# Deferring the value products, halving them, and running row maxima 16 score pairs ahead in the last attention of a two-layer transformer

### Which function is being tuned?

```python
def _L1_ffn_ref(x, Wq, Wk, Wv, Wo, g1, b1, g2, b2, Wg, W1, W2):
    xn = layer_norm(x, g1, b1)
    q = (xn @ Wq).reshape(B, S, H, dk).transpose(0, 2, 1, 3)    # H 16, dk 8; k and v alike
    scores = jnp.einsum('bhqd,bhkd->bhqk', q, k) / np.sqrt(dk)
    attn = jax.nn.softmax(scores, axis=-1)
    o = jnp.einsum('bhqk,bhkd->bhqd', attn, v)
    o = o.transpose(0, 2, 1, 3).reshape(B, S, D) @ Wo
    x = x + o
    xn2 = layer_norm(x, g2, b2)
    ...                                                         # gate, top 2 of 8 experts, their sum
    return x + moe
```

### What was edited?

- The pairs follow a table: 12 inside unit 0, 8 in each of units 1 to 3, 6 in unit 4, 8 in unit 5, 2 in unit 6, none in unit 7. The maxima of the next unit are handled in key tile 1 and not 2.
- `values` is issued in two halves of 256 queries, behind the second and the fourth score product of a key tile. The product of a unit's last key tile moves into key tile 0 of the next unit; that unit's copy follows ScalarE's exponentials of key tile 0, and the back transposes move to key tile 1.
- `back` and `row_project` claim banks of ring S instead of C0 and ring W. `row_outT` and `row_project` come one key tile later. The filler matmuls (`warm`, identity times identity) in units 4 and 5 are dropped; four each are added before the first scores of the second cross attention and before its first step.
- Small steps of the expert block move by a key tile, and VectorE's `normalise(4, 0)` moves behind unit 6's key tile 0.

```diff
+        PAIRS = [[(2, 1)] * QT] + [[(1, 1)] * QT] * 3 + [[(1, 1), (1, 1), (1, 0), (1, 0)], [(1, 1)] * QT,
+                                                         [(1, 0), (1, 0), (0, 0), (0, 0)], [(0, 0)] * QT]
...
                 scores(a, 1)
+                warm("T", 4)
...
                         if b == 1 and e == 6:
+                            warm("T", 4)
                             scores(xa[1], 0)
...
-                def values(u, kt, pv):
+                def values(u, kt, half):
                     b, g = uu[u]
-                    taken(pe, ("sst", u, kt, G4 - 1))
+                    pv, w = BANK[at[("spv", u)][0]], slice(S // 2 * half, S // 2 * (half + 1))
+                    if not half:
+                        taken(pe, ("sst", u, kt, G4 - 1))
                     for j in range(G4):
-                        last = mm(pv[STRIP * j:STRIP * (j + 1), :], VS[b][:, kt, G4 * g + j, :],
-                                  PT[:, (4 * kt + j) % NPT, :], start=(kt == 0), stop=(kt == QT - 1))
-                    last.then_inc(full(("spv", u)) if kt == QT - 1 else p_used, 1)
+                        last = mm(pv[STRIP * j:STRIP * (j + 1), w], VS[b][:, kt, G4 * g + j, :],
+                                  PT[:, 4 * kt + j, w], start=(kt == 0 and half == 0),
+                                  stop=(kt == QT - 1 and half == 1), skip_group_check=True)
+                    if half:
+                        last.then_inc(full(("spv", u)) if kt == QT - 1 else p_used, 1)
...
-                    ps = claim("A", ("sO", u))
+                    ps = claim("S", ("sO", u))
...
-                    ps = claim("W", ("sproj", b))
+                    ps = claim("S", ("sproj", b))
...
                             if j == 1:
-                                score_pair()
-                            if j == 2 and kt == 0 and u:
-                                back(u - 1)
-                            if j == 2 and kt == 1:
-                                pv = claim("A", ("spv", u))
-                            if j == 2 and kt:
-                                values(u, kt - 1, pv)
-                        if kt == 2 and u + 1 < len(uu):
+                                for _ in range(PAIRS[u][kt][0]):
+                                    score_pair()
+                                if kt == 1 and u:
+                                    back(u - 1)
+                            if j % 2 and kt == 0 and u:
+                                values(u - 1, QT - 1, j // 2)
+                            if j == 3 and kt == 1:
+                                claim("A", ("spv", u))
+                                for half in range(2):
+                                    values(u, 0, half)
+                            if j % 2 and kt >= 2:
+                                values(u, kt - 1, j // 2)
+                        if kt == 1 and u + 1 < len(uu):
                             maxima(u + 1)
-                        if u and g == 0 and kt == 1:
+                        if u and g == 0 and kt == 2:
                             row_outT(b - 1)
-                        if u and g == 0 and kt == 2:
+                        if u and g == 0 and kt == 3:
                             row_project(b - 1)
-                        if u == 0 or (b and g == 0 and kt >= 2) or (b and g == 1 and kt == 0):
+                        if u == 0:
                             warm("W", 2)
-                        score_pair()
+                        for _ in range(PAIRS[u][kt][1]):
+                            score_pair()
                         ffn1_first(u, kt)
-                    values(u, QT - 1, pv)
+                for half in range(2):
+                    values(len(uu) - 1, QT - 1, half)
                 back(len(uu) - 1)
...
                 for u in range(len(uu)):                      # ScalarE
-                    if u:
-                        back(u - 1)
                     for kt in range(QT):
...
+                        if kt == 0 and u:
+                            back(u - 1)
...
                     for kt in range(QT):                      # VectorE
-                        maxima(1)
-                        if kt == 0 and u:
+                        maxima(PAIRS[u][kt][0])
+                        if kt == 1 and u:
                             back(u - 1)
-                        maxima(1)
-                        if u and g == 0 and kt == 2:
+                        if u and g == 0 and kt == 3:
                             row_project(b - 1)
-                        if u == len(uu) - 3 and kt == 3:
-                            normalise(4, b - 1)
+                        maxima(PAIRS[u][kt][1])
+                        if u == len(uu) - 2 and kt == 0:
+                            normalise(4, 0)
```

More of the change, by code:

```diff
@@ L637, in ffn1_first @@
                 u -= len(units) - 2
-                if (u, kt) == (0, 0):
+                if (u, kt) == (0, 1):
                     xt(4, 0, "W")
-                if (u, kt) == (0, 1):
+                if (u, kt) == (0, 2):
                     gate(1, 0, "S")
@@ L991, in ffn1_first @@
                 u -= len(units) - 2
-                if (u, kt) == (0, 0):
+                if (u, kt) == (0, 1):
                     xt(4, 0)
-                if (u, kt) == (0, 2):
+                if (u, kt) == (0, 3):
                     gate(1, 0)
-                if (u, kt) == (0, 3):
                     up1(0, 0)
@@ L1393, in back @@
                     ps = filled(dve, ("sO", u))
-                    v = ps[:, :].rearrange("p (q j d) -> p q j d", q=QT, j=G4)
+                    v = ps[:, 0:S].rearrange("p (q j d) -> p q j d", q=QT, j=G4)
                     z = zs[:, u % 2, :, :]
```

### What does the profiler show before the change?

How to read it: one execution, slowest core, us unless ns; L and a number is a source line. 1 busy time by engine, 2 the same in 40 slices (tenths; PEclk the granted TensorE clock), 3 DMA queues, 4 the chain that set the end, 5 groups by cost and what they waited for, 6 DMA issues and landing times. The chain is left out here.

```text
span 414.3 us, 7211 instructions
## 1 busy us (share of the span) xinstructions
PE 381.2 (92%) x2574; PEld 224.6 (54%) x2574; DVE 276.0 (67%) x812; ACT 233.7 (56%) x672; POOL 52.0 (13%) x89
## 2 busy tenths in 40 slices
PE   6799999999999999999799978997999989999996
PEld 2456877668887654676477856242222232232644
DVE  2465887569887267636777957578888877961352
ACT  2354787557978416211567665026777775878220
POOL 2000480002000110002290200200000001010020
PEclk9999999999999999999889999999999998999999
DMA  7940000000000000000000019108300000000000
GB/s 170 270 109 0 2 2 1 2 0 2 2 2 2 0 0 2 0 2 0 3 1 2 2 38 237 31 2 231 74 2 1 3 3 0 1 2 0 2 26 27
DMA packets 14659, 13.01 MB, mean 31 GB/s; under 512 B 2912, under 2 KB 13375, under 8 KB 14239
## 3 DMA queue, kind: packets, MB, share of 16 engines
q1 hardware_dynamic: 13774, 11.51, 11.6%
q10 hardware_dynamic: 849, 1.04, 1.1%
HBM read 8.80 MB, written 3.67 MB: 30 GB/s over the span
## 5 line engine op out<-in xcount | busy, mean ns | idle before, releaser
L1388 DVE TENSOR_REDUCE mx<-pS 128x2 f32<-128x1024 f32 x64 | 75.4, 1217 | 17.6 <-PE pS L697 17.3
L1041 ACT ACTIVATE R<-pT 128x512 f32<-128x512 f32 x87 | 49.5, 606 | 10.9 <-PE pT L759 10.8
L873 ACT ACTIVATE prob<-prob,nm 128x154 f32<-128x154 f32 x128 | 52.6, 413 | 3.3 <-DVE nm L1157 3.2
L428 PE MATMUL pC<-space,turned 128*128 128x128 f32 x384 | 51.6, 278 | 0.0
L428 PEld LDWEIGHTS pC<-space,turned 128*128 128x128 f32 x384 | 47.6, 195 | 0.5 <-issue 0.5
L886 ACT COPY turned<-pT 128x512 f32<-128x512 f32 x48 | 28.1, 585 | 28.8 <-PE pT L405 28.8
L396 PE MATMUL pS<-space,R 64*128 64x154 f32 x384 | 38.5, 320 | 3.4 <-DVE R L1129 1.8
L1157 DVE CUSTOM_DVE_ANT_0 prob<-pS,maskb 128x154 f32<-128x154 f32 x128 | 33.0, 314 | 11.7 <-PE pS L396 11.3
L1178 DVE TENSOR_TENSOR prob<-prob,rz 128x616 f32<-128x616 f32 x48 | 39.5, 823 | 1.6
L405 PE MATMUL pT<-ident,prob 128*128 128x128 f32 x192 | 32.3, 292 | 7.1 <-DVE prob L1178 6.7
L705 PE MATMUL pC<-R,space 128*32 128x512 f32 x256 | 35.0, 619 | 2.0 <-ACT R L1041 1.9
(11 more groups left out here) (204 smaller groups left out, 596.9 us busy)
## 6 DMA issues: line engine op xcount, KB each, us to landing
space<-parts_scratch SPq DMA_DIRECT2D x8, 384.0 KB, 6.9
parts_scratch<-space SPq DMA_DIRECT2D x6, 256.0 KB, 2.4
parts_scratch<-space SPq DMA_DIRECT2D x2, 384.0 KB, 2.5
parts_scratch<-space SPq DMA_DIRECT2D x6, 128.0 KB, 2.5
x<-in_x_dram SPq DMA_DIRECT2D x2, 256.0 KB, 7.1
space<-in_L_xattn_Wq_dram ACTq DMA_DIRECT2D x2, 256.0 KB, 8.6
space<-in_L_xattn_Wo_dram SPq DMA_DIRECT2D x1, 512.0 KB, 10.8
upw<-in_L_ffn_up_w_dram SPq DMA_DIRECT2D x1, 512.0 KB, 7.2
```

What stands on the lines that cost most here:

```text
L428: last = mm(ps[:, 0:D], turned[:, k % 3, j * P:(j + 1) * P], a.VO[:, b, g, j, :], start=(g == 0 and j == 0), stop=False, skip_group_check= ...
L873: last = A.activation(p, p, ACT.Exp, bias=nm[:, k % 4, j:j + 1], scale=-1.0, accum_out=z[:, k % 4, j:j + 1])
L1041: A.activation(PT[:, 4 * kt + j, :], ps[:, :], ACT.Exp, scale=SSCALE)\
L1388: V.tensor_reduce(mx[:, u % 2, k // 2, j:j + 2], ps[:, :].rearrange("p (i k) -> p i k", i=2), AX.X, ALU.max).then_inc(freed(("ss", u, k)), 1)
```

### How long did it take before?

| what | value |
|---|---|
| time, median of 3 runs (lowest to highest) | 419.24 us (418.67 to 420.34) |
| the profiled execution: its own time | 416.13 us |
| the profiled execution: span of the trace | 414.3 us |
| TensorE (PE) busy, share of the span | 381.2 us, 92% |
| VectorE (DVE) busy | 276.0 us, 67% |
| ScalarE (ACT) busy | 233.7 us, 56% |
| GpSimd (POOL) busy | 52.0 us, 13% |

### What was predicted before the run?

No engine was taken as sole limit; ScalarE's copy waited on the value product. Terms of minus 3.6, minus 3.5, plus 2 and minus 1 us gave minus 6.1, some taken off for shared banks: 413.8 us, range 409.5 to 418.5.

### What happened to the run time?

New time over old: 0.9938, so faster.

| | before | changed |
|---|---|---|
| median of 20 executions | 418.25 us | 415.23 us |
| lowest to highest | 414.17 to 420.34 us | 413.84 to 420.15 us |
| the profiled execution: time / span | 416.13 / 414.3 us | 414.49 / 412.7 us |
| busy TensorE / VectorE / ScalarE | 381.2 / 276.0 / 233.7 us | 376.9 / 275.2 / 234.6 us |

The ratio is 0.9938 (95% interval 0.9914 to 0.9962): faster by 0.6%, about 2.6 us. It is taken on fast runs alone; the two medians differ by 3.0 us. The traces differ by only 1.6 us, because the profiled execution of before was 2.1 us under its median and the changed one 0.7 us.

The account below looks back on a forecast made before the run.

Parts of the forecast that it names:

- the prediction's own adverse case: Last attention: shared banks and doubled matmuls cost 0.4 us per unit, unit 0 grows 4, unit 4 yields 2; near 423 us.
- Plain units, deferring the product saves 0.6 us each: Units 1 to 3 and 5 to 7: value product behind the next unit's first score products; minus 3.6 us in all.
- Running the pairs further ahead: Unit 0: four more pairs, their four maxima 4.9 us on VectorE, partly taken by idle time; plus 2 us.
- Twice as many value matmuls of half the length: Value products on nearly full TensorE: a reason for less gain; with shared banks, 0.4 us per unit in the adverse estimate.
- Unit 0 costs 2 us: First unit of the last attention: four more maxima are 4.9 us, of which VectorE's idle time takes part; plus 2 us.
- Unit 4 gains 3.5 us by the other bank, fewer pairs and no fillers: Unit 4: other bank ring, two pairs fewer and no filler should remove TensorE's 1.49 us stall and clock drop; minus 3.5 us.
- The clock at the second cross attention, minus 1 us: Start of the second cross attention: eight fillers, four on a busy TensorE, may keep the clock up; minus 1 us net.
- The shared banks cost something: Outputs share the pairs' two banks, TensorE passes waits to ScalarE; some, unsized, taken off the summed gain.

### Why the kernel got faster, and by about half of what was predicted

The main cause of the outcome: the last attention now has shorter units and a much shorter fifth one (unit 4: 16.66 to 12.27 us; units 1 to 3: 11.37 to about 10.8 us each), and pays for most of it in its first unit, which went from 13.82 to 18.73 us. What stays is 0.6% of the kernel (ratio 0.9938). The prediction was 413.8 us, the median is 415.23 us, inside the range of 409.5 to 418.5 us; against the median before of the same 20 and 20 executions, 3.0 us were gained where 5.4 us were forecast from the earlier median. That the total came out in the range is in part luck: the first unit cost more than the prediction's own adverse case had (plus 4 us), units 5 to 7 gave nothing where 1.8 us were forecast, and the fifth unit gave more than forecast, not for the reasons stated. The terms below are differences of the two traces, which lie only 1.6 us apart.

- *Plain units, deferring the product saves 0.6 us each.* Right for units 1 to 3 (minus 0.59, 0.49 and 0.60 us). With the product alone put back at the unit's end ScalarE stood idle 1.19 us ahead of its copy again, and a unit took 11.68 us. What is left is close to VectorE's own work: from 306.80 to 317.67 us, one unit's length, it was busy 9.8 us and idle 1.05 us. (The prediction had 10.3 us, from single maxima of 1.217 us; in a row their records overlap, and eight take 9.34 us.) Wrong for units 5 to 7, where minus 1.8 us was forecast and plus 0.42 us came (minus 0.44, plus 0.36, plus 0.50). The half microsecond of unit 7 goes with the product that it took over from unit 6: with the product back at the unit's end unit 7 took 10.68 us, 0.55 us less. Why unit 6 grew was not isolated.
- *Running the pairs further ahead was counted only as a cost.* This is the step of the reasoning that missed a mechanism. The row maxima reach the next unit through a copy and four DMAs of 2 KB, 3.09 us from the first issue to TensorE's release. In the kernel before, the value product at the unit's end kept the matmuls going over the last of it (it ran up to 319.04 us, the next matmul began at 318.98 us). With the product deferred, but the pairs put back to 12 ahead and the maxima back to key tile 2, TensorE waited 1.16 us, a plain unit took 12.36 to 12.38 us, and the kernel 421.27 us, 1.1% slower than before. With 16 ahead nothing waits for these DMAs. So deferring and running further ahead pay only together. The Trainium skill, DMA: Bandwidth & Descriptors, section "Anatomy of one DMA — SWDGE (gpsimd) path", gives about 2.0 us fixed per DMA, most of it the receipt of the last write, for a queue of another engine than the one used here. The 3.09 us are of the same order, and hold the issuing of four DMAs as well.
- *Twice as many value matmuls of half the length were counted only as a cost.* With whole products plain units took 10.80 to 10.93 us, hardly more than with halves, but units 4 and 5 took 25.40 us instead of 23.42 us, with the clock at 0.82 and 0.84 on the mean of two windows of 5 us there, and the kernel was no longer faster than before (418.56 us, ratio 0.9992, interval 0.9955 to 1.003). In its trace 2.6 us more were lost ahead of the loop, where the code is the same. So the halves did not cost, and in units 4 and 5 they saved 2 us; why there, was not isolated.
- *Unit 0 costs 2 us.* This is the mis-sized term: 4.91 us. With 12 ahead unit 0 took 12.80 us, 1.02 us less than before, as its last product is no longer in it; so its extra pairs cost 5.93 us in the new arrangement. Of these, 1.60 us are TensorE's clock: while it waits for VectorE's banks the granted clock falls to 0.50, and the slow matmuls behind it leave VectorE without a pair for 2.65 us. Fillers in these waits kept the clock at 1.00 and took the gap to 1.03 us and unit 0 to 17.13 us. The other 4.33 us are near the four more maxima: seven in a row span 8.00 us, one 1.22 us, so four more take 4.5 us, an estimate, and VectorE's idle time took in almost nothing of them. The prediction had let it take in 2.9 us of 4.9 us, more than the 2.44 us for which VectorE waited for pairs in all of unit 0 before (0.62, 1.04, 0.47 and 0.31 us). That activity keeps the clock and idleness lets it fall is also what the Trainium skill, TensorE: Matmul & The Clock Gate, section "What's actually happening", states; this trace agrees, with 0.50 behind the waits and 1.00 with the fillers.
- *Unit 4 gains 3.5 us by the other bank, fewer pairs and no fillers.* The size was near (4.39 us), but only part of the reasons. The bank gives nothing in the new arrangement: with the projection back in its old ring, units 4 and 5 took the same 23.42 us. The later place gives nothing: a key tile earlier they took 22.92 us. On the kernel before, the bank and the dropped fillers, not parted, took 1.84 us off unit 4, and TensorE still waited 1.70 us for the addition. Taken back one at a time in the changed kernel, the deferred product was worth 1.73 us of unit 4 (14.00 us without it, with the clock at 0.50 in 341 to 343 us, which is in that figure), the two pairs fewer, with the maxima a key tile earlier, 0.72 us (12.99 us), and the halves 0.48 us (12.75 us). So the deferred product, which the prediction had for the other units only, is worth about as much in unit 4 as bank and fillers together.
- *The clock at the second cross attention, minus 1 us.* The way was right, the size about half. 205 to 207 us ran at 1.00 instead of 0.50. The same query projection, before and changed, starts at 194.04 and 193.88 us, at 197.64 and 198.27 us behind the first four fillers, and at 213.75 and 213.09 us behind the slow stretch: the fillers cost 0.8 us and the clock gave 1.3 us, 0.5 us net. The rest of the 0.85 us by which the loop began earlier lies elsewhere. The fillers don't hold the clock every time: of seven traced executions that have them, two still fell to 0.50 there (with whole products, and with the projection a key tile earlier), and with whole products that cost 1.65 us.
- *The shared banks cost something.* In a plain unit TensorE waited 0.83 to 0.92 us for a bank ahead of the back transposes, and VectorE then 1.04 or 1.05 us for the next pair, within the 10.8 us. It is not known what a unit would take without it.

### What carries over to other kernels?

When a product is moved off the end of a stage, ask what else was landing behind it: here DMAs of 3 us, the last of them hidden by that product, which would have become the new limit had their source not been moved earlier in the same edit. Work that runs further ahead has to be done somewhere first; price it at full cost on the engine that is already full there, let idle time take in no more than the idle time that the rows show, and look whether the waits it gives TensorE lower its clock. Where whole times scatter by a few microseconds, compare the durations of the changed stages in the traces, and see where the traced execution lies among the others.

### What did the runs show of the hardware?

- Halving a value product into 256 queries did not cost what doubling the number of matmuls suggests: in four strips of 32 columns side by side, eight matmuls of 512 spanned 1.06 us and sixteen of 256, back to back, 1.07 us. Set apart, each half of eight spanned 0.64 us, and the busy time of the group rose from 35.0 to 39.9 us.
- At the very start of the program the same two pairs of matmuls took 0.79 and 0.68 us in one execution and 1.40 and 1.24 us in another, and the trace gave a granted clock of 1.00 for 2 to 18 us in both. The trace's own record of the clock begins at 6.12 us in the one and at 15.28 us in the other, and the column shows 1.00 for what lies ahead of it. So it can't be trusted in the first 15 us; the durations of equal matmuls can.
- At a granted clock of 0.50 the sixteen value matmuls of 256 spanned 1.93 us instead of 1.07 us, and the eight of 512 1.94 us instead of 1.06 us.
